# Work of VectorE and GpSimd placed inside the steps of a recurrent scan, and the normalizations behind the scan ordered tile by tile

## The edit

DVE's mixes and keys of later tiles are put into the steps of the scans of tiles 0 to 3, between the outer product and the state's addition, and the bonus sums into steps 24 to 34. The root of the keys' norm goes from a power on POOL to ACT's square root and a reciprocal on DVE (tiles 2 to 4). The product with k_a and the packing of b_t go from DVE to POOL, two small operations with a constant to ACT. POOL's bonus work gets steps of its own. PE's order beside the steps becomes lora, r, lora_out, k, value. Behind the scan, tiles 0 to 3 go through the group norm before tile 4 has arrived, and projection, residual and LayerNorm follow by tile; the squares and the turned tiles get places of their own in SBUF and PSUM.

```diff
-                fn(a_tok[:, j % 2], ps(6 + pbank(j), D, 2 * D), ACT.Sigmoid).then_inc(a_ready, 1)
+                if j >= 1:
+                    act.wait_ge(keys_step, pk_done(j - 1))
+                step(fn(a_tok[:, j % 2], ps(6 + pbank(j), D, 2 * D), ACT.Sigmoid))
+                fn(am, a_tok[:, j % 2], ACT.Copy, bias=-1.0)
+                fn(a_tok[:, j % 2], a_tok[:, j % 2], ACT.Copy, scale=-1.0).then_inc(a_ready, 1)
...
+            def root_k(j):
+                act.wait_ge(ss_ready, j + 1)
+                fn(rn[:], ss[:], ACT.Sqrt).then_inc(rn_ready, 1)
...
             lora(0)
+            copy_rv(0)
...
             for j in range(3):
-                if j >= 1:
-                    square_k(j + 1)
                 scan_awb(2 * j + 1)
+                lora(j + 2)
+                gates(j + 2)
                 if j >= 1:
                     scan_copy(2 * j - 1)
                 scan_awb(2 * j + 2)
-                lora(j + 2)
-                gates(j + 2)
+                copy_rv(j + 2)
+                square_k(j + 2)
                 scan_copy(2 * j)
-            square_k(4)
+                root_k(j + 2)
             scan_awb(7)
...
+            load_table(ACT.Sqrt)
             scan_copy(8)
-            scan_copy(9)
...
+            square_o(0)
+            square_o(1)
+            square_o(2)
+            square_o(3)
+            scan_copy(9)
+            root(0)
+            root(1)
+            root(2)
+            root(3)
+            y_turned(0)
+            square_o(4)
+            y_turned(1)
+            root(4)
+            y_turned(2)
+            y_turned(3)
             load_table(ACT.Gelu)
+            y_turned(4)
...
+            def mix_delta(j):
...
-                now = xnT[:, :, B + j * P:B + (j + 1) * P]
...
-                    dve.wait_ge(proj_mm, j - 1)
+                step(v.tensor_tensor(delta, xnT[:, :, j * P:(j + 1) * P], xnT[:, :, B + j * P:B + (j + 1) * P],
+                                     ALU.subtract))
+            def mix_one(j, m):
+                if j >= 2 and m == 0:
+                    dve.wait_ge(proj_mm, value_done(j - 2))
+                for k in range(KD):
+                    ins = v.scalar_tensor_tensor(mix[:, j % 2, m, k], delta[:, k],
+                                                 pvec[:, MIX + 2 * m + k:MIX + 2 * m + k + 1],
+                                                 xnT[:, k, B + j * P:B + (j + 1) * P], ALU.mult, ALU.add)
+                if m == 4:
+                    ins.then_inc(mix_ready, 1)
...
+                if j >= 1:
+                    dve.wait_ge(keys_step, pa_done(j - 1))
+                v.tensor_tensor(kk, psk, rows[:, KK_], ALU.mult).then_inc(keys_step, 1)
+                dve.wait_ge(am_ready, j + 1)
+                v.scalar_tensor_tensor(pack[:, j, :, PK], hc(am), 1.0, hc(psk), ALU.add, ALU.mult)\
+                    .then_inc(keys_step, 1)
...
             def keys_norm(j):
...
+                if j >= 2:
+                    step(v.reciprocal(rn[:], rn[:]))
+                v.tensor_tensor(pack[:, j, :, PA].rearrange("p h (o c) -> p h o c", o=2), hoc(kk),
+                                rn[:].rearrange("p (h o) -> p h o", h=HG).unsqueeze(3).broadcast_to([P, HG, 2, HD]),
+                                ALU.mult).then_inc(keys_step, 1)
+            def bonus_sum(j):
+                dve.wait_ge(rk_ready, j + 1)
+                v.tensor_reduce(bs[:, j], bonus[:, j].rearrange("p (h d) -> p h d", h=NH), X, ALU.add)\
+                    .then_inc(bs_ready, 1)
+            def beside(t):
+                j, u = t // TPT, t % TPT
+                if j < 2:
+                    if u == 0:
+                        mix_delta(j + 3)
+                    if u < 5:
+                        mix_one(j + 3, u)
+                if j < 3 and u == 6:
+                    keys(j + 2)
+                if j < 3 and u == 7:
+                    keys_sum(j + 2)
+                if 1 <= j < 4 and u == 1:
+                    keys_norm(j + 1)
+                if t in (24, 26, 28, 30, 34):
...
+                    beside(t)
...
-            scan(0)
-            keys(2)
-            keys_sum(2)
-            mixes(3)
-            keys_norm(2)
...
-            for j in range(NT):
-                dve.wait_ge(rk_ready, j + 1)
-                v.tensor_reduce(bs[:, j], bonus[:, j].rearrange("p (h d) -> p h d", h=NH), X, ALU.add)\
-                    .then_inc(bs_ready, 1)
+            for j in range(NT):
+                scan(j)
...
-            dve.wait_ge(grs_ready, 1)
-            step(v.reciprocal(grs[:], grs[:]))
...
+            def norm_o(j):
                 y = xn_tok[:, j]
+                dve.wait_ge(grs_ready, j + 1)
+                step(v.reciprocal(grs[:, j], grs[:, j]))
...
+            add_attn = add_to_h(lambda j: (ps(3 + j % 2, 0, D), wo_mm, j + 1))
+            def residual(j):
+                add_attn(j)
+                ln_stats(1, j)
+            for j in range(4):
+                center_o(j)
+            for j in range(4):
+                var_o(j)
+            norm_o(0)
+            norm_o(1)
+            center_o(4)
+            norm_o(2)
+            var_o(4)
+            norm_o(3)
+            norm_o(4)
+            residual(0)
+            residual(1)
+            ln_apply(1, 0)
+            residual(2)
+            ln_apply(1, 1)
+            residual(3)
+            ln_apply(1, 2)
+            residual(4)
+            ln_apply(1, 3)
+            ln_apply(1, 4)
...
+            def scale_am(j):
+                pool.wait_ge(a_ready, j + 1)
+                g.tensor_tensor(am, am, rows[:, KA_], ALU.mult).then_inc(am_ready, 1)
...
+            def pack_b(j):
+                pool.wait_ge(keys_step, pa_done(j))
+                g.tensor_tensor(pack[:, j, :, PB], pack[:, j, :, PA],
+                                a_tok[:, j % 2].rearrange("p (h c) -> p h c", h=HG), ALU.mult).then_inc(k_packed, 1)
...
+            def rk_first(j):
...
+                step(g.tensor_tensor(bonus[:, j].rearrange("p (h c) -> p h c", h=HG),
+                                     pack[:, j, :, PR], pack[:, j, :, PK], ALU.mult))
...
+            def bias_first(j):
+                pool.wait_ge(bs_ready, j + 1)
+                step(g.tensor_tensor(bonus[:, j].rearrange("p (h o c) -> p h o c", h=HG, o=2),
+                                     pack[:, j, :, PV].rearrange("p h (o c) -> p h o c", o=2),
+                                     bs[:, j].rearrange("p (h o) -> p h o", h=HG).unsqueeze(3)
+                                     .broadcast_to([P, HG, 2, HD]), ALU.mult))
...
+            def bias_second(j):
+                step(g.tensor_tensor(bonus[:, j], bonus[:, j], rows[:, GNB], ALU.add))
...
+            def times_g(j):
+                pool.wait_ge(g_ready, j + 1)
+                step(g.tensor_tensor(bonus[:, j], bonus[:, j], g_tok[:, j], ALU.mult))
+                g.tensor_tensor(g_tok[:, j], g_tok[:, j], rows[:, GNW], ALU.mult).then_inc(bonus_ready, 1)
...
+            BESIDE = {4: (rk_first, 0), 5: (rk_second, 0), 12: (rk_first, 1), 13: (rk_second, 1),
+                      20: (rk_first, 2), 21: (rk_second, 2), 23: (rk_first, 3), 24: (rk_second, 3),
+                      26: (bias_first, 0), 27: (bias_second, 0), 28: (rk_first, 4), 29: (rk_second, 4),
+                      30: (bias_first, 1), 31: (bias_second, 1), 32: (bias_first, 2), 33: (bias_second, 2),
...
+                      34: (bias_first, 3), 35: (bias_second, 3), 36: (bias_first, 4), 37: (bias_second, 4)}
...
+            def beside(t):
+                j, u = t // TPT, t % TPT
+                if j < 3 and u == 3:
+                    scale_am(j + 2)
+                if 1 <= j < 4 and u == 1:
+                    pack_b(j + 1)
+                if t in BESIDE:
+                    fn, tile = BESIDE[t]
+                    fn(tile)
...
+            scale_am(0)
             key_pow(0)
+            pack_b(0)
+            scale_am(1)
             key_pow(1)
+            pack_b(1)
             scan_kv(0)
             scan_kv(1)
-            scan(0)
-            key_pow(2)
...
+            for j in range(NT):
+                scan(j)
+            for j in range(NT):
+                times_g(j)
```

More of the change, by code:

```diff
@@ L260, in build, with kk_done, pk_done, pa_done @@
         rv_packed, w_packed, a_ready = [sem(n) for n in ("rv_packed", "w_packed", "a_ready")]
-        kk_ready, sq_ready, ss_ready, rn_ready, k_packed = [sem(n) for n in (
-            "kk_ready", "sq_ready", "ss_ready", "rn_ready", "k_packed")]
+        keys_step, am_ready, sq_ready, ss_ready, rn_ready, k_packed = [sem(n) for n in (
+            "keys_step", "am_ready", "sq_ready", "ss_ready", "rn_ready", "k_packed")]
+        def kk_done(j):
+            return 3 * j + 1
+        def pk_done(j):
+            return 3 * j + 2
+        def pa_done(j):
+            return 3 * j + 3
+        def lora_done(j):
+            return 2 * j + 1
+        def value_done(j):
+            return 2 * j + 2
```

(94 more changed lines are left out.)

18 lines of the change are left out of this document (7 added, 11 removed).

## What the kernel has to compute

```python
xr, xw, xk, xv, xa = (h + (shifted - h) * x_m for each of five x_m)      # "mixes"
r, k, v = xr @ W_r, xk @ W_k, xv @ W_v
log_w = -softplus(-(tanh(xw @ w_lora_a) @ w_lora_b + w_lora_bias)) - 0.5
a = sigmoid(xa @ a_lora_a @ a_lora_b + a_lora_bias)
g = sigmoid(r @ g_lora_a) @ g_lora_b + g_lora_bias
kk = k * k_k;  kk = kk / max(norm(kk per head), 1e-12)                    # "keys"
k = k * (1 + (a - 1) * k_a)
def step(S, (r_t, w_t, k_t, v_t, a_t, b_t)):     # 38 steps, a_t = -kk, b_t = kk * a
    sa = einsum('bhij,bhj->bhi', S, a_t)
    S = S * exp(w_t) + sa * b_t + v_t * k_t
    return S, einsum('bhij,bhj->bhi', S, r_t)
o = group_norm(o per head) * gn_weight + gn_bias
bonus = (r * k * r_k).sum(per head) * v
h = h + ((o + bonus) * g) @ W_o                  # then LayerNorm, feed-forward, ...
```

## Where the time went without the edit

| what | value |
|---|---|
| median of 3 runs | 595.32 us |
| the profiled execution: its time, its span | 593.29 us, 591.5 us |
| busy in the span: PE, DVE, ACT, POOL | 498.7, 334.8, 132.7, 187.1 us |
| DVE between the scans of tiles 0 and 1 | 84.68 to 92.44 us |
| DVE between the scans of tiles 1 and 2 | 122.22 to 129.98 us |
| DVE between the scans of tiles 2 and 3 | 159.76 to 167.41 us, of it 3.01 us idle until POOL's power is there |
| 200 to 210 us (scan of tile 4): busy PE, DVE, POOL | 10.00, 8.65, 7.11 us |
| PE's granted clock at 200 to 220, 230 to 240, 240 to 250 us, as a share of full speed | 1.00, 0.50, 0.77 |

### Profiler output for the unedited kernel

One profiled execution on the slowest core, in us unless ns is written; L12 is line 12 of the kernel. 1 busy time (PEld: TensorE's weight loads), 2 busy tenths in 40 slices (PEclk: granted clock), 3 DMA queues, 4 the chain that ended last, 5 costly groups with the idle time before them and its releaser, 6 DMA issues. The chain is left out here.

```text
span 591.5 us, 8401 instructions
## 1 busy us (share of the span) xinstructions
PE 498.7 (84%) x2718; PEld 363.1 (61%) x2718; DVE 334.8 (57%) x1224; ACT 132.7 (22%) x379; POOL 187.1 (32%) x199
## 2 busy tenths in 40 slices
PE   4972976949859992699979699999998999999996
PEld 3651444626435562444766498898865659988885
DVE  0389898998969876955481677767513240000002
ACT  1122020200201112243213334434421311111110
POOL 0214675666656749300121233333201030000003
PEclk9986997989979996789998755555555789999999
DMA  9905603012030000830038100000000020169843
GB/s 268 395 5 124 218 14 106 2 54 71 1 109 20 1 18 14 291 137 0 0 119 308 51 7 5 6 9 6 9 1 0 1 67 12 35 225 313 283 135 98
DMA packets 36888, 52.34 MB, mean 88 GB/s; under 512 B 9441, under 2 KB 30379, under 8 KB 35860
## 3 DMA queue, kind: packets, MB, share of 16 engines
q1 hardware_dynamic: 36372, 50.55, 26.1%
q0 software_dynamic: 480, 1.31, 0.8%
HBM read 44.05 MB, written 9.90 MB: 91 GB/s over the span
## 5 line engine op out<-in xcount | busy, mean ns | idle before, releaser
L499 PE MATMUL psum<-r 128*128 128x80 f32 (+2 forms) x432 | 69.9, 319 | 0.9 <-ACT r L1035 0.7
L1580 POOL TENSOR_TENSOR sr<-r 128x512 f32<-128x512 f32 x38 | 48.7, 1283 | 62.9 <-DVE r L1270 62.9
L621 PE MATMUL psum<-r,ident 128*128 128x512 f32 x76 | 44.6, 671 | 28.0 <-DVE r L1258 27.7
L499 PEld LDWEIGHTS psum<-r 128*128 128x128 f32 (+1 forms) x432 | 57.0, 182 | 8.4 <-ACT r L1035 1.1
L1521 DVE TENSOR_TENSOR r<-r,psum 128x320 f32<-128x320 f32 x16 | 7.8, 487 | 79.2 <-ACT r L1127 79.2
L617 PE MATMUL psum<-r,ident 128*128 128x512 f32 x76 | 44.4, 668 | 9.7 <-POOL r L1568 9.7
L763 PE MATMUL psum<-r 128*128 128x38 f32 x192 | 41.2, 394 | 6.5 <-POOL r L1635 5.7
L632 PEld LDWEIGHTS psum<-sr,ident 128*128 128x128 f32 x320 | 40.3, 192 | 8.8 <-issue 7.7
L763 PEld LDWEIGHTS psum<-r 128*128 128x128 f32 x192 | 39.0, 308 | 8.2 <-POOL r L1635 6.4
L632 PE MATMUL psum<-sr,ident 128*128 128x128 f32 (+1 forms) x320 | 42.2, 277 | 0.5 <-POOL sr L1580 0.5
L1568 POOL TENSOR_TENSOR r<-r 128x512 f32<-128x512 f32 x38 | 40.9, 1077 | 2.9 <-DMA r<-r 2.9
(11 more groups left out here) (238 smaller groups left out, 903.3 us busy)
## 6 DMA issues: line engine op xcount, KB each, us to landing
r<-in_gate_up SPq DMA_DIRECT2D x8, 1024.0 KB, 6.2
r<-in_down SPq DMA_DIRECT2D x12, 512.0 KB, 8.4
packed_dram<-r SPq DMA_DIRECT2D x4, 768.0 KB, 3.2
r<-packed_dram SPq DMA_DIRECT2D x3, 768.0 KB, 5.0
xs_dram<-in_zero SPq DMA_DIRECT2D x16, 128.0 KB, 2.6
w1t<-in_gate_up SPq DMA_DIRECT2D x2, 1024.0 KB, 5.6
sr<-in_down SPq DMA_DIRECT2D x4, 512.0 KB, 7.8
w2t<-in_gate_up SPq DMA_DIRECT2D x2, 1024.0 KB, 7.1
```

The source lines that it names most:

```text
L499: ins = mm(dst, lhs(k), rhs(k), start=(k == 0), stop=(k == chunks - 1))
L621: mm(ps(x_bank(t), 0, ST), ident[:], decayed[t % 2], start=False, stop=True).then_inc(x_mm, 1)
L1580: g.tensor_tensor(dst, s4(state[t % 2]), along_i(tcol(t, PR)), ALU.mult).then_inc(sr_ready, 1)
```

## A guess before measuring

The prediction took the step's ring of five DVE operations, at least about 3.4 us a step, to bound the kernel through the scan. It summed 11 + 3 - 2 - 1 + 8 to 19 to 20 us less: 575.5 us, range 566 to 584.

## Measured

Change in run time: -3.6%.

The changed kernel takes 572.46 us (571.98 to 574.05, 4 runs), the kernel before 594.7 us in the same comparison: a ratio of 0.9635, 95% interval 0.9604 to 0.9666. The profiled execution has a span of 570.2 us, after 591.5.

A forecast was written before the change was run, and what follows sets the result against it.

The forecast's parts named there:

- the scan was to give 12 us: Scans: about 11 us from removing the stretches, 3 from shorter waits, less up to 2 for POOL and DVE colliding.
- Work in the steps: Between scans: three stretches, about 23 us, vanish; most of their DVE work moves into steps, leaving about 11 us gain.
- the shorter waits after each stretch: Steps just after each stretch between scans: DVE's waits for PE shrink, giving 3 us more.
- Collisions of POOL and DVE: In the scan steps: POOL's new work of about 0.7 us fits, but some collides with DVE, losing 1 to 2 us.
- The start: Ahead of the scan: the first k by v waits for the packing of tile 1, costing about 1 us.
- The part behind the scan: Last state to first feed-forward matmul: four tiles normed while the fifth is fetched, no bonus sums ahead; 7 to 8 us sooner.
- PE's projections at half clock and the tail of LayerNorm stay: Behind the scan: these two were taken as unchanged, with the first feed-forward matmul 7 to 8 us sooner.
- The rival: In the steps: moved work blocks the ring across engines, 2 us in most of 24 steps, about 602 us; slower 0.03.

## Looking back

### Why the prediction came out near the time, and where it missed

The forecast was 575.5 us (19 to 20 us less); the kernel takes 572.46 us, 22.2 us less, inside the forecast's 566 to 584. The sum was near in part by luck, because two terms missed in opposite directions: the scan was to give 12 us and gave 18.2, the part behind it was to give 7 to 8 us and gave 3.3.

**The main cause.** The keys and mixes no longer stop the recurrence. Before the change three stretches of 7.76, 7.76 and 7.65 us ran no step; afterwards there is none, and the scan from its first operation to the last state went from 163.9 to 145.7 us, 18.2 of the 21.3 us by which the two profiled spans differ. A kernel in which only DVE's keys and mixes were moved back between the scans, with the root on ACT and the products on POOL kept, took 584.6 us, and its scan was 157.4 us long. So where the work stands is worth 11.8 us of the scan, and the rest of the change there, above all what was taken off DVE, 6.4.

**Work in the steps, right.** The forecast had the three stretches at 23 us and 11 to 12 us of work coming back into the steps, and 1 to 2 us of collisions on top. The trace has 23.2 us and 12.8 us, bonus sums and collisions among them.

**Shorter waits, mis-sized.** The forecast put 3 us on "the shorter waits after each stretch". In the two steps behind each stretch DVE had waited 5.8 us for PE in all (0.91 and 1.21, 0.91 and 1.21, 0.90 and 0.62), and afterwards it waits there for nothing. Over the whole scan its waits for PE fell from 14.2 to 6.4 us, so by 7.8; most of the other 2.0 us were short waits of 0.15 to 0.44 us in other steps, whose time DVE's moved work now fills. A large part of the 5.8 us was PE's clock: behind a stretch the granted clock was 0.70 of full (130 to 139 us before the change), so that it was partly the lower of its two levels, 1.2 GHz; PE had stood still 7.9 us just before; in the changed kernel it is 1.00 at 92 to 101 us, 2.4 GHz. This agrees with the Trainium skill, "TensorE: Matmul & The Clock Gate", Part 1: The HAM clock gate, which has the array at 1.2 GHz when idle and at 2.4 GHz when busy. The test: with the work between the scans and matmuls of no use added on PE there, the granted clock behind the first stretch went from 0.63 to 1.00, and the waits of the two steps behind it fell from 0.91 and 2.17 us to 0.36 and 0.50. The kernel went from 584.6 to 580.3 us while doing more work, but of that only 1.7 us came in the scan, because DVE waited 2.4 us for the added matmuls to end behind the third stretch; most of the rest came behind the scan, where PE's clock happened to rise sooner.

**Collisions of POOL and DVE, too dear.** The forecast had 1 to 2 us for them. Of the ten mixes in the steps (two operations each) seven took 0.60 to 0.61 us and three, beside POOL's added operations, 0.84 to 0.92: together 0.8 us.

**The start, right in size and wrong in the reason.** Step 0 begins 1.5 us later (1 us was forecast). The wait is not mainly the packing of tile 1 on POOL, as the forecast had it: DVE waits 2.17 us for POOL's product with k_a of tile 0, which stands behind two small operations of ACT, and the packed keys of tile 0 leave 2.0 us later (49.58 for 47.55 us, the issue of their transfer).

**The part behind the scan: the step that failed.** The forecast was 7 to 8 us less between the last state and the first feed-forward matmul, with "PE's projections at half clock and the tail of LayerNorm stay". It was 3.3 us less. The normed tiles did come 5.5 us sooner (from the end of the last state's addition to the end of the last norm 17.6 us for 23.1), but from there to the first feed-forward matmul took 12.7 us for 10.4. The half clock did not stay as it was, it spread: before the change PE ran only the first two of its five output projections at half clock (2.07 us) and the last three in 1.13 us each, after it all five take 2.04 to 2.07 us, at a granted clock of 0.50 (213 to 229 us), and DVE has the residual of tile 0 behind all norms, for which PE waits 1.5 us. The first eight feed-forward matmuls were at half clock before as well (3.88 us, then 4.12). The test: with matmuls of no use added so that PE did not stand still, and DVE's order kept, the projections took 1.10 to 1.13 us, the first feed-forward matmul came 27.8 us behind the last state for 30.9, which is 6.4 us less than before the change and close to the forecast, the first GELU 30.3 us for 35.1, and the kernel took 567.15 us. So the low clock kept 3.1 us of the forecast gain away: the forecast had left it as it was.

What the order alone gave is less sure. With the stages put back over all five tiles, and the bonus sums left in the steps, the first feed-forward matmul came 32.5 us behind the last state, 1.7 us less than before the change, and the first GELU 35.0 us, as with the tile-by-tile order (35.1; 38.1 before). That the 3.3 us are near the 3.4 us of the bonus sums is chance: without them DVE waits 5.2 us for the fifth tile's output where it had waited 2.5, and the 3.1 us at the GELU come from DVE operations beside which POOL's products for the bonus no longer run (6.0 us for 8.1 from the fifth tile's arrival to the first normed tile) and from feed-forward matmuls at full clock (2.43 us for 3.88). And the clock differs between kernels that do the same on PE from the last state on: with the residual of tile 0 ahead of the norms of tiles 3 and 4 it rose in the second projection, before the new order had reached PE, and the first GELU came at 32.7 us; the kernel's 571.05 us can't be told from 572.46.

**The other side.** The rival, that the work in the steps would block the ring across engines at 2 us a step, did not come: in steps 1 to 30 DVE waits for PE twice, 0.16 and 0.15 us, and for ACT's root not at all, as it is asked for two steps after it could start. The 1.6 us less behind the first GELU have no part in the change that the traces show; they stay unexplained.

### What to carry to other kernels

Work that an engine does between the rounds of a recurrence costs its own length and, on top, the waits behind it when PE's clock has fallen in the meantime; put it in small pieces inside the rounds, in the engine's own gap (11.8 us of the scan here). When stages are overlapped tile by tile, look at PE's durations too: a projection at 2.07 us in place of 1.13 can take back all that an earlier start gives. Check at the next fixed point of both traces, here the first GELU, what has arrived: work that is taken away ahead of a wait, as the bonus sums here, may only make the wait longer. And when an edit makes a kernel faster, see that the time was won in the part that was edited.

### What the runs showed of the hardware that was not expected

- Matmuls that no one reads made PE's other work faster: added behind the scan they put the first GELU 4.8 us sooner (35.1 to 30.3 us), and added in the stretches between the scans they took the pair of matmuls behind them from 2.08 to 1.02 us. The dose matters: one fp32 matmul of 128x128 by 512 columns is two records and takes 0.88 us at full clock (7.03 us for eight); eight in place of five made PE late by 2.1 us behind the scan, and eight behind a stretch of 3.7 us made DVE wait 2.4 us.
- The granted clock behind the scan was not settled by what PE did there: with the same work and the same pauses since the last state, the second output projection took 2.07 us in two of the kernels here, and 1.81 and 1.88 us, the clock rising in it, in two others.
- A DVE subtraction of 128x256 with both inputs in SBUF took 1.30 us where 0.42 is usual, while POOL's product ran from 87.25 to 88.30 us beside it; the five large operations of a step, which read at most one input from SBUF, keep their 0.68 to 0.69 us. The Trainium skill, "GPSIMD Engine Reference", 1. Specifications, says that POOL shares its SBUF interfaces with VectorE and contends with instructions that have two SBUF inputs, and the trace agrees.
- The root on ACT costs 0.2 us and a table load of 1.28 us ahead of it. The Trainium skill, "ScalarE activation tables: per-element evaluation and per-set limits", What a function is on this engine, puts two functions of different sets one load of 1283 ns apart; the trace has 1.28. Inside the steps nobody waits for it; between the scans DVE did, for 1.51 us.
